# Value products of two units back to back, behind both pairs of scores

## The diff under test

In an even unit no value products are made; in an odd unit u those of the units u-3 and u-2 follow each other, behind both pairs of scores.

```diff
                     scores(i, u, 0)
                     if ffn and u in AT_FFN:
                         gate_up(i, AT_FFN.index(u))
-                    if u >= LAG:
+                    scores(i, u, 1)
+                    if u % 2 and u > LAG:
+                        weigh(i, u - LAG - 1)
                         weigh(i, u - LAG)
-                    if u < LAG and ffn:
+                    if u % 2 and u < LAG and ffn:
+                        weigh(i - 1, UNITS + u - LAG - 1)
                         weigh(i - 1, UNITS + u - LAG)
-                    scores(i, u, 1)
                     if ffn:
                         if u in AT_WO:
                             project_attn(i, AT_WO.index(u))
```

## The computation

```python
h = _layernorm(x) * (1 + ca) + sa
q, k, v = h @ wq.T, h @ wk.T, h @ wv.T            # 16 heads, 8 KV heads, width 16
attn = softmax(einsum('bhqd,bhkd->bhqk', q, k) * scale)
x = x + ga * (einsum('bhqk,bhkd->bhqd', attn, v) @ wo.T)
h = _layernorm(x) * (1 + cb) + sb
gate, up = split(einsum('bsd,hd->bsh', h, ternary(w_gate_up)))
x = x + gb * einsum('bsh,dh->bsd', rms_norm(silu(gate) * up), ternary(w_proj))
```

## The kernel as it stood

| | before |
|---|---|
| time, median of 3 runs | 474.04 us (472.43 to 475.09) |
| span of the profiled execution | 470.5 us |
| TensorE busy | 434.2 us (92%) |
| ScalarE busy | 304.0 us (65%) |
| VectorE busy | 319.3 us (68%) |
| GpSimd busy | 126.8 us (27%) |
| value products (line 912), 1024 records | 138.8 us, 614 ns each |
| scores (line 899), 470 records | 136.8 us, 385 ns each |
| exponentials (line 694), 235 from the score banks | 230.0 us, 1023 ns each |

### Profiler output for the unedited kernel

How to read it: one execution, slowest core, us unless ns; L and a number is a source line. 1 busy time by engine, 2 the same in 40 slices (tenths; PEclk the granted TensorE clock), 3 DMA queues, 4 the chain that set the end, 5 groups by cost and what they waited for, 6 DMA issues and landing times.

```text
span 470.5 us, 8636 instructions
## 1 busy us (share of the span) xinstructions
PE 434.2 (92%) x2764; PEld 194.6 (41%) x2764; DVE 319.3 (68%) x736; ACT 304.0 (65%) x378; POOL 126.8 (27%) x142
## 2 busy tenths in 40 slices
PE   7994979697999999999989999999899999999993
PEld 7561542121333344444433444444334445438552
DVE  4999869999535576658535766585367575847676
ACT  2542459585987786777757867777677777660441
POOL 3058001551000014333300143333002433320391
PEclk9898899798999999999989999999999999999998
DMA  8921589502113020303030303030400000000001
GB/s 260 319 92 67 180 238 226 133 17 74 36 56 91 3 90 2 92 0 92 24 114 1 90 0 91 0 90 23 114 1 0 0 1 0 0 23 22 1 0 46
DMA packets 26098, 31.86 MB, mean 68 GB/s; under 512 B 3408, under 2 KB 19792, under 8 KB 26064
## 3 DMA queue, kind: packets, MB, share of 16 engines
q1 hardware_dynamic: 24784, 29.37, 22.0%
q0 software_dynamic: 480, 1.57, 0.9%
q10 hardware_dynamic: 800, 0.53, 0.4%
HBM read 20.32 MB, written 6.95 MB: 58 GB/s over the span
## 4 chain that ended last, share of the span: by engine, by line
PE 63%; DVE 26%; issue 6%; ACT 2%; POOL 1%; DMA 1%; DVEq 0%; ACTq 0%; POOLq 0%
PE pv L912 19%; PE scores L899 17%; PE ffn L952 8%; PE ffn L966 4%; PE scores L806 2%; DVE w_cut L1308 2%; DVE probs L1239 2%; PE scores L1081 1%; DVE w_pos L1324 1%; DVE w_sum L1303 1%; PE misc L929 1%; PE ffn L826 1%; PE pv L806 1%; DVE rsq_tmp L1128 1%; DVE pv_squares L1386 1%
## 5 line engine op out<-in xcount | busy, mean ns | idle before, releaser
L694 ACT ACTIVATE probs<-scores 128x1024 f32<-128x1024 f32 x235 | 230.0, 1023 | 85.9 <-PE scores L899 85.3
L912 PE MATMUL pv<-probs,v_op 128*32 128x512 f32 x1024 | 138.8, 614 | 10.5 <-DVE pv_squares L1386 10.4
L899 PE MATMUL scores<-q_op,k_op 98*128 98x512 bf16 x470 | 136.8, 385 | 2.2 <-DVE rest L1232 1.5
L899 PEld LDWEIGHTS scores<-q_op,k_op 98*128 98x128 bf16 x470 | 35.3, 99 | 118.1 <-ACT probs L694 94.9
L596 POOL TENSOR_TENSOR w_neg<-w_pos 128x256 f32<-128x256 f32 x42 | 30.1, 717 | 95.6 <-DVE w_pos L1430 95.6
L1427 DVE SCALAR_TENSOR_TENSOR w_neg<-w_pos,ffn 128x256 f32<-128x256 f32 x48 | 20.2, 421 | 50.2 <-ACT w_pos L698 49.0
L952 PE MATMUL ffn<-w_stage,w_gu_t 128*128 128x256 f16 x384 | 49.9, 272 | 1.7 <-DVE w_pos L1430 1.7
L952 PEld LDWEIGHTS ffn<-w_stage,w_gu_t 128*128 128x128 bf16 x384 | 36.6, 97 | 18.7 <-DVE w_pos L1430 4.6
L912 PEld LDWEIGHTS pv<-probs,v_op 128*32 128x32 f32 x1024 | 20.3, 108 | 56.1 <-issue 41.3
L593 POOL TENSOR_TENSOR w_neg<-w_pos 128x256 f32<-128x256 f32 x6 | 3.7, 624 | 124.6 <-DVE w_pos L1430 124.6
L1167 DVE TENSOR_TENSOR w_neg<-w_pos,w_neg 128x256 f16<-128x256 f32 x48 | 34.4, 716 | 1.6
(11 more groups left out here) (220 smaller groups left out, 508.8 us busy)
## 6 DMA issues: line engine op xcount, KB each, us to landing
v_op<-v_all SPq DMA_DIRECT2D x16, 256.0 KB
q_scratch<-probs SPq DMA_DIRECT2D x8, 384.0 KB, 2.9
q_op<-q_scratch SPq DMA_DIRECT2D x16, 192.0 KB
q_op<-q_scratch SPq DMA_DIRECT2D x48, 64.0 KB
k_op<-k_scratch SPq DMA_DIRECT2D x16, 192.0 KB
k_op<-k_scratch SPq DMA_DIRECT2D x48, 64.0 KB
x_sb<-_attn_hidden_states_dram SPq DMA_DIRECT2D x4, 512.0 KB, 8.6
w_stage<-in_L_ffn_w_gate_up_dram SPq DMA_DIRECT2D x2, 1024.0 KB, 13.7
```

Source lines behind the costliest of these rows:

```text
L694: nc.scalar.activation(probs[:, u % RING, p], scores_bank(i, u, p)[:], ACT.Exp).then_inc(probs_made, 1)
L899: ins = mm(scores_bank(i, u, p)[:, e, :], k_op[rows, 2 * g + p, kt * P:(kt + 1) * P], q_op[rows, 4 * g + 2 * p + e, :], start=True, stop=True)
L912: ins = mm(pv_ps[32 * h:32 * h + 32, :], v_op[:, g, kt, h // 2, :], probs[:, u % RING, h // 2, h % 2, :], start=(kt == 0), stop=(kt == KT ...
```

## A guess before measuring

ScalarE was taken to bound the kernel away from the FFN steps, TensorE in FFN units. The terms +11 +7 -6, with some waits overlapping, were taken as about +10 us: 484 us, range 472 to 495.

## Timing with the edit

Run time went up by 4.0%.

The changed kernel takes 491.26 us (median of 4 runs, 490.49 to 495.24) against 473.36 us (4 runs, 472.43 to 475.09) before: a ratio of 1.0396, 95% interval 1.0355 to 1.0436. The profiled execution spans 488.9 us against 470.5 us, 18.4 us more.

What follows compares the result with a forecast made beforehand.

Steps and rivals of the forecast that it cites:

- Doubling saves about 0.2 us per doubled group.: TensorE, about 64 doubled groups: every second switch between scores and value products goes, 0.2 us saved each.
- In plain units ScalarE runs dry, 5.1 us per pair against 4.2, some 11 us in all.: Blocks 1 to 3, two score banks: 0.9 us lost in some four pairs of units per block, 11 us.
- Block 0, with three banks, neither gains nor loses.: Block 0: with three score banks ScalarE hardly starves, so nothing gained or lost.
- In FFN stretches the new waits cost 7 us and the doubled groups save 6: about +1.: FFN stretches: 0.4 us of waiting in 18 pairs, 7 us, against 6 us saved in 30 doubled groups.
- the hole: FFN pairs: TensorE has 1.3 us between gate products, tanh and VectorE need 1.6 to 1.7; 0.4 us lost.
- The saving: FFN stretches: 6 us saved in 30 doubled groups.
- The three terms: Whole kernel: +11 us in plain units, +7 us of FFN waits, -6 us saved in FFN doubled groups.
- the FFN term: FFN stretches: +7 us of waits on tanh and VectorE, -6 us from doubled groups.
- the overlap: Whole kernel: some of the waits overlap, so the terms are taken as about +10 us.

Runs made afterwards that it cites:

- the plain half alone: Doubling only in units 28 to 31 and 0 to 9 of blocks 1 to 3, against the kernel before: 486.43 us, ratio 1.0284.
- the FFN half alone: Doubling only in units 10 to 27 of blocks 1 to 3, against the kernel before: 482.63 us, ratio 1.0206.

## Review

### Why the prediction was right, and where its sum was off

The main cause of the slowdown from 473.36 to 491.26 us is that two groups of value products in a row last longer than two score banks can feed ScalarE. Where no FFN steps run, a pair of units went from 4.17 to 5.03 us, and these stretches lost 11.5 of the 18.4 us. The smaller cause lies in the FFN stretches, which lost 7.0 us: without a value group between them, the gate products of the odd unit come too early and wait for VectorE.

- *Doubling saves about 0.2 us per doubled group.* Right. In the FFN stretch a pair of units gained 0.23 us before the new wait is counted. The doubled group lasts 1.86 us against 2 x 1.00, and what stands ahead of a value group is about 0.1 us longer than elsewhere (gate products 0.97 us against 0.88, a pair of scores 0.53 against 0.43), which now happens half as often. The Trainium skill, TensorEngine Tiling (Array Packing), section Key Properties, says that changing the tiling mode drains TensorE. The traces agree as far as these numbers go, with about 0.2 us for one change to the 32-column value products and back; they do not show that the drain is the cause.
- *In plain units ScalarE runs dry, 5.1 us per pair against 4.2, some 11 us in all.* Right in the mechanism: 5.03 against 4.17 us, 11.5 us in all, and ScalarE stands still for 1.25 us in such a pair. The number of banks is the condition, as a run showed: with the third score bank taken from block 0, its doubled pair went from 4.17 to 5.09 us (and the kernel to 499.44 us), while single groups with the same two banks took 4.17 us (474.13 us). With the third bank ScalarE's gap was 0.40 us. The place behind both pairs of scores is not the cause: single groups put there took 474.77 us against 472.68. The Trainium skill, Perfetto Trace Analysis, section Optimization Strategy, says that a gap which repeats on the engine that should be saturated can mean too few buffers for the next tile. The gap of ScalarE and what the third bank did to it agree. That the totals agree is partly luck. The forecast counted four pairs of 0.9 us in each stretch, but the stretches are not only such pairs: next to the FFN steps a pair lost 0.7 us, and around the output projection pairs lost 1.2 to 1.3 us in the first stretch, while in the last one of the two there gained 0.2 us, since TensorE had waited 1.32 us for VectorE there before. And the kernel before ran one of the three stretches at a lower clock; at the time of the stretch after it, the loss would be about 13 us.
- *Block 0, with three banks, neither gains nor loses.* Right in the total, by an offset that the forecast did not have: its end came 0.4 us earlier. A steady pair went from 3.93 to 4.17 us. But at the first two changes of quad TensorE waits for VectorE's transpose, until 90.0 and 111.3 us before and until 90.2 and 111.5 us after, so that VectorE and not the pairs sets when these quads go on: the first wait shrank from 3.99 to 0.47 us, since the next quad's products come later.
- *In FFN stretches the new waits cost 7 us and the doubled groups save 6: about +1.* This is the step that failed, in its size. The stretches lost 7.0 us, and 8.1 us in the trace of the kernel that doubled there alone (482.63 us). The mechanism was the forecast one, and where a projection stands between two steps (behind units 12 and 14) the hole was 0.43 us, as forecast. But the forecast took that hole for all six pairs. Units 10, 18 and 26 have no step in the unit before, hence no projection behind them: there the profile shows 0.71, 0.82 and 1.16 us of waiting in a block, not 0.27. Before, only the last of these places waited, 0.56 us. Behind unit 22 a sum of squares fills the hole. And in units 17 and 25, which have no step, ScalarE's exponentials hold the scores up instead (0.24 us each), which the forecast left out. The saving was sized about right: 27 doubled groups, not 30, at 0.23 us make 6.2 us. No run took VectorE's wait away by itself, so this division of the 7.0 us is read from the waits.

The three terms given add up to +12 us; the forecast took them as about +10 us, for 484 us, since some waits would overlap. The kernel lost 17.9 us. Of the 8 us between, 6 are the FFN term and 2 the overlap, of which the stages show nothing.

### What to carry to other kernels

Batching one kind of work on TensorE saves a change of kind, here about 0.2 us there and back. But the batch, with the first new input behind it, must be shorter than the work that its consumer still has in hand. With two banks ScalarE had 1.25 us of exponentials left when the batch of 1.86 us began, new scores reached it 2.50 us after that start (240.10 to 242.60), and it stood still for the 1.25 us between. With a third bank it had 2.16 us left and stood still for 0.40 us. Before a group is moved out from between a producer and the next user of the same buffer, add up what is left between them in each unit by itself: the units with least left, here those without a projection, paid most.

### What the runs showed of the hardware

TensorE's clock fell in one variant and not in the other after much the same pause. At the first pass of the loop TensorE waits for VectorE ahead of the output projection: 1.61 us in the changed kernel and 1.71 us with the plain half alone; of the 4.5 to 4.6 us up to the end of that wait it was busy for 2.9 us in both. In the changed kernel the granted clock stayed at 1.00, its upper level of 2.4 GHz, and the projection took 1.99 us. In the other it fell; the stretch behind the wait shows 0.62, a mean between the upper level and half of it, 1.2 GHz:

```profile
151.40:155.90 4.50, 4.50 (x16) 2.66 (x16) 1.16 (x3) 0.46 (x1) 0.00 (x0) 0.62 0.00 0
```

and the projection took 3.14 us. From the doubled group ahead of the wait to the first gate products, 28.76 us passed at a mean granted clock of 0.94, against 26.98 us at 1.00 in the changed kernel.

Such stretches hold most of the excess of the two halves over the whole. The profiled executions of the halves, the slowest of their four, span 11.6 and 16.6 us more than the kernel before, 28.2 us together, against 18.4 us for the whole change. Five stretches account for 8.3 of the 9.8 us between. With the plain half alone they are the one just named, the third stretch between FFN steps (42.27 us at 0.96 against 40.58 us at 1.00 in the changed kernel) and the end behind the last gate products (61.28 us at 0.94 against 59.65 us at 0.96). With the FFN half alone they are the third stretch between FFN steps (37.98 us at 0.96 against 36.33 us at 1.00 in the kernel before) and the end (60.87 us at 0.93 against 59.31 us at 0.97).

In the changed kernel the longest wait ahead of a doubled group, 4.55 us in block 0, was followed by 3.60 us at a granted clock of 0.50, and that group took 3.64 us in place of 1.92.
